# Attention pass: residual addition and row maximum as one accumulating VectorE instruction per tile

## The chip, the cores and the metric

One Trainium2 chip, one core. The metric is the device time of one execution in microseconds (us), the median of several runs. Lower is better. TensorE is the matrix engine, VectorE and ScalarE the elementwise ones, GpSimd and SyncE the other two; SBUF is the on-chip memory, PSUM the accumulator memory that matmuls write.

## The reference, cut to what matters

The whole program is one decoder layer over `x` of 16 sequences x 256 tokens x 256 channels: an RWKV-like time mixing and channel mixing, cross attention to a context of 120 positions (16 heads of 16), and a feed-forward block whose activations are quantised to 16 bits with one scale for the whole tensor. Two pieces touch the change:

```python
def layernorm(x, axis=-1, eps=1e-05):
    m = jnp.mean(x, axis=axis, keepdims=True)
    v = jnp.var(x, axis=axis, keepdims=True)
    return (x - m) / jnp.sqrt(v + eps)

def quantize_a16(x):
    amax = jnp.clip(jnp.max(jnp.abs(x)), 1e-08, None)
    scale = 32767.0 / amax
    return jnp.clip(jnp.round(x * scale), -32768.0, 32767.0) / scale

# attention of the normalised x to the context, added to x, then the feed-forward block:
x = x + attention(layernorm(x), ctx) @ Wo.T
h = layernorm(x)      # its largest magnitude sets quantize_a16's scale
```

The kernel takes the largest magnitude of the normalised `x` from each row's largest and smallest element and that row's mean and variance. So behind the attention it needs, for every token, the sum `x + attention`, its statistics, its maximum and its minimum.

## The kernel before, in words

`build` runs seven passes one after the other (prepare, time mix, channel mix, project, attention, hidden, output). Tokens lie on the 128 partitions: `xs` holds all of `x` as 32 tiles of 128 tokens x 256 channels in fp32, two tiles (`TILES`) to a sequence. Engines are programmed one by one, each with its own ordered list of instructions; semaphores order them against each other.

The attention pass (from L1163) runs over the 16 sequences b. What sets the order on each engine is written out by hand:

- TensorE (`step`, pairs p = 0 to 7): `scores(b + 2, p)` (L1339, the scores of four heads of one tile into one of two PSUM banks `a_ps_s`), `logits(b, p)` (L1353, `a_ps_p`); at p = 1 the transposes of the maxima (`a_ps_top`) and `weigh(b - 1, 1)`; at p = 5 `weigh(b, 0)` (L1369, `a_ps_a`); at the end `output(b - 1)` (L1378, the matmul with `w_o` into the one bank `a_ps_m`).
- ScalarE: the exponentials `a_probs` (L1238), and the inverse of their sums `a_rsum` by logarithm and exponential (L1230, L1232).
- VectorE (`step`, n = 0 to 7): `maxima(b + 2, n)` (L1257, the row maximum of each group of scores, `a_top`); at n = 1, behind that maximum, `rows_of_maxima(b + 1)` (L1278, a copy `a_top_t`) and `residual(b - 2)`; at n = 3 `normalise(b - 1, 1)` (L1284, `a_heads`); at the end `split(b + 2)` (L1266 to L1272) and `normalise(b, 0)`. For b = 14 and 15 there are no maxima and no split left. `residual(14)` and `residual(15)` stand behind the loop.

`a_ps_s` has two banks, so the scores of n wait for the maximum of n - 2: `scores(b + 2, 2)` and `(b + 2, 3)` wait for the maxima of n = 0 and 1, and `scores(b + 2, 4)` for that of n = 2, which on VectorE is the first one behind `residual`.

`residual(b)` is the block that the change edits. It waits for the semaphore `wo` (the output matmul), adds (L1289), signals `x`, and after waiting for `x` takes the statistics of each tile (`bn_stats`, L1293), the maximum of both tiles at once (L1294) and the minimum (L1295). `x` is also what the next `output` on TensorE waits for, since it overwrites `a_ps_m`. The statistics, `x_max` and `x_min` are read only in the next pass (the hidden pass, L131 and L1494).

Of the kernel before, what the change touches and what calls it, by code (L numbers as in the profile page):

```python
# [12 lines left out]
ALU = mybir.AluOpType  # L13
ACT = mybir.ActivationFunctionType
AX = mybir.AxisListType
# [19 lines left out]
NEG_HUGE = -1e38  # L35
# [7 lines left out]
def wait(eng, sem, g, per=1, k=0, back=0):  # L43

    if isinstance(g, int) and g < back:
        return
    eng.wait_ge(sem, (g - back) * per + (k + 1))  # L47


def within(g, count=G):  # L50

    return not isinstance(g, int) or 0 <= g < count
# [1095 lines left out]
TILES = T // P  # L1148
# [14 lines left out]
def attention_pass(nc, shared, dram):  # L1163

    with ExitStack() as stack:
        m = Memory(nc, stack, shared["whole"])
        xs, stats, values, x_max, x_min = (shared[n] for n in ("xs", "stats", "values", "x_max", "x_min"))
# [10 lines left out]
        ps_m, ps_top = m.ps("a_ps_m", [P, TILES, C]), m.ps("a_ps_top")  # L1178
        top_bank = ps_top[:].bitcast(BF16)
        s = {n: m.sem("a_" + n) for n in """top_in v_block  # L1180
            scores top top_split top_tr top_t logits probs sums ln rsum heads wo x""".split()}
# [3 lines left out]
        def part_of_top(part):  # L1185
            return top_parts[:, :, part * H:(part + 1) * H]

        with nc.Block() as block:
            @block.sync
            def _(sp):  # L1190
                def load(b):

                    wait(sp, s["logits"], b, PAIRS, PAIRS - 1, back=SLOTTED)
                    load_rows(sp, dram, q_pack[b % SLOTTED], k_pack[b % SLOTTED], b, rows_in[b % SLOTTED])

                def maxima_rows(b):

                    wait(sp, s["top_t"], b)
                    sp.dma_start(q_pack[b % SLOTTED][Q_ROWS:Q_ROWS + PARTS, :, :], top_t[:]).then_inc(s["top_in"], 16)

                load(LOADED_BEFORE)
                maxima_rows(0)
                for b in range(B):
                    if b + 1 < B:
                        maxima_rows(b + 1)
                    if b >= 1 and b + LOADED_BEFORE < B:
                        load(b + LOADED_BEFORE)
# [41 lines left out]
            @block.vector  # L1249
            def _(dve):  # L1250
                def maxima(b, n):

                    wait(dve, s["scores"], b, SCORES, n)
                    if n == 0:
                        wait(dve, s["top_split"], b, 4, 3, back=1)
                    quad, tile = n // TILES, n % TILES
                    dve.tensor_reduce(top[:, tile, quad * 4:quad * 4 + 4],  # L1257
                                      ps_s[n % 2][:, 0:4 * S2].rearrange("p (h s) -> p h s", h=4), AX.X, ALU.max,
                                      negate=True).then_inc(s["top"], 1)

                def split(b):

                    steps = 4
                    wait(dve, s["top"], b, SCORES, SCORES - 1)
                    wait(dve, s["top_tr"], b, back=1)
                    dve.tensor_copy(part_of_top(0), top[:]).then_inc(s["top_split"], 1)  # L1266
                    wait(dve, s["top_split"], b, steps, 0)
                    dve.tensor_tensor(top_rest[:], top[:], part_of_top(0), ALU.subtract).then_inc(s["top_split"], 1)
                    wait(dve, s["top_split"], b, steps, 1)
                    dve.tensor_copy(part_of_top(1), top_rest[:]).then_inc(s["top_split"], 1)  # L1270
                    wait(dve, s["top_split"], b, steps, 2)
                    dve.tensor_tensor(part_of_top(2), top_rest[:], part_of_top(1), ALU.subtract).then_inc(s["top_split"], 1)  # L1272

                def rows_of_maxima(b):
                    wait(dve, s["top_tr"], b)

                    wait(dve, s["top_in"], b, 16, 15, back=1)
                    dve.tensor_copy(top_t[:], top_bank[0:PARTS * H, 0:T]).then_inc(s["top_t"], 1)  # L1278

                def normalise(b, i, o):  # L1280

                    wait(dve, s["rsum"], b, OCTETS, o)
                    wait(dve, s["wo"], b, back=2)
                    dve.tensor_tensor(heads[i][:, o, :], ps_a[o][:, 0, :], rsum[:, o, :], ALU.mult).then_inc(s["heads"], 1)  # L1284

                def residual(b):
                    two = bass.ds(b * TILES, TILES)
                    wait(dve, s["wo"], b)
                    dve.tensor_tensor(xs[:, two, :], xs[:, two, :], ps_m[:], ALU.add).then_inc(s["x"], 1)  # L1289
                    for t in range(TILES):  # L1290
                        one = bass.ds(b * TILES + t, 1)
                        wait(dve, s["x"], b)
                        dve.bn_stats(stats[:, one, :], xs[:, one, :])  # L1293
                    dve.tensor_reduce(x_max[:, two], xs[:, two, :], AX.X, ALU.max)  # L1294
                    dve.tensor_reduce(x_min[:, two], xs[:, two, :], AX.X, ALU.min)  # L1295

                def step(b, i):
                    ahead = within(b + 2, B)
                    for n in range(SCORES):
                        if ahead:  # L1300
                            maxima(b + 2, n)
                        if n == 1:
                            if within(b + 1, B):
                                rows_of_maxima(b + 1)
                            if within(b - 2, B):
                                residual(b - 2)
                        if n == 3 and within(b - 1, B):
                            normalise(b - 1, 1 - i, 1)
                    if ahead:
                        split(b + 2)  # L1310
                    normalise(b, i, 0)

                for b in range(2):
                    for n in range(SCORES):
                        maxima(b, n)
                    split(b)
                    if b == 0:
                        rows_of_maxima(0)
                for b in range(B):
                    step(b, b % 2)  # L1320
                residual(B - 2)
                normalise(B - 1, (B - 1) % 2, 1)
                residual(B - 1)

            @block.tensor
# [471 lines left out]
```

## Time and profile before

| | us |
|---|---|
| three timed runs, median (lowest to highest) | 966.0 (963.84 to 966.41) |
| the profiled execution, its own time | 967.2 |
| span of that execution in the profile | 965.4 |
| TensorE busy | 786.4 |
| VectorE busy | 693.6 |
| ScalarE busy | 551.5 |

The span is what the profiler recorded from the first to the last instruction; the execution's own time lies 1.8 us above it. Busy times are sums over the span. A name such as `a_ps_s` is a tile of the attention pass (`a_`), in PSUM (`ps`); L and a number is a line of the kernel. The row of an instruction shows its start, its duration, and in brackets how long its engine had been idle and who ended that. Rows of VectorE overlap: an instruction may start before the row of the one ahead has ended.

### The profile page before, as it was taken

To read this page: it belongs to the slowest core of one execution; us is meant where nothing else is said; L and a number is where in the kernel's file an instruction comes from. 1 tells how busy PE (TensorE), PEld (TensorE's weight loads), DVE (VectorE), ACT (ScalarE), POOL (GpSimd) and SP (SyncE) were. 2 spreads that over 40 slices of the span, in tenths; PEclk is the share of its full clock that TensorE was granted. 3 is DMA by queue.
4 is the path that set the end of the run, shared out by engine and by line. 5 is a ranking of instruction groups with operands and counts; after the bars stand their busy time and mean duration, and the time that the engine had idled before them with its cause. 6 is when DMAs were issued, how large, how long until landed. Compare 5 with 4: busy or idle time off the path is not lost. (4 is left out here: it accounts for less than half of the span.)

```text
span 965.4 us, 14774 instructions
## 1 busy us (share of the span) xinstructions
PE 786.4 (81%) x5192; PEld 601.3 (62%) x5200; DVE 693.6 (72%) x1112; ACT 551.5 (57%) x867; POOL 128.4 (13%) x100
## 2 busy tenths in 40 slices
PE   4743999999739999999996766599989975984898
PEld 3632888888527788887786333366666642442897
DVE  1361799999867776776774593778887845995797
ACT  1444899987526544455531544255555543775994
POOL 2000000000021022221022980000000002330000
PEclk9975999999969999999998779599999996998899
DMA  9834000000020000000001759446566000000012
GB/s 240 174 62 50 1 1 1 1 1 1 0 98 1 1 1 0 0 0 0 0 0 52 183 118 229 113 83 117 101 121 123 9 2 6 1 0 0 22 66 88
DMA packets 48728, 49.88 MB, mean 52 GB/s; under 512 B 16315, under 2 KB 44987, under 8 KB 46779
## 3 DMA queue, kind: packets, MB, share of 16 engines
q1 hardware_dynamic: 48675, 49.18, 23.2%
q8 instruction: 32, 0.52, 0.2%
q14 instruction: 21, 0.17, 0.1%
HBM read 33.37 MB, written 15.40 MB: 51 GB/s over the span
## 5 line engine op out<-in xcount | busy, mean ns | idle before, releaser
L866 PE MATMUL c_ps_h<-c_xk,c_wk 128*128 128x512 f32 x384 | 97.7, 404 | 18.9 <-DVE c_xk L805 9.5
L1257 DVE TENSOR_REDUCE a_top<-a_ps_s 128x4 f32<-128x480 f32 x128 | 78.2, 652 | 28.3 <-PE a_ps_s L1339 26.8
L866 PEld LDWEIGHTS c_ps_h<-c_xk,c_wk 128*128 128x128 f32 x384 | 69.8, 191 | 44.6 <-DVE c_square L831 20.8
L874 PE MATMUL c_ps_o<-c_wv,c_squares 128*128 128x256 f32 x768 | 94.2, 284 | 0.0
L1238 ACT ACTIVATE a_probs<-a_ps_p 120x512 f32<-120x512 f32 x128 | 70.1, 590 | 40.6 <-PE a_ps_p L1353 40.4
L874 PEld LDWEIGHTS c_ps_o<-c_wv,c_squares 128*128 128x128 f32 x768 | 92.7, 192 | 0.1
L1685 PE MATMUL o_ps<-w_out,o_hi 128*128 128x256 f32 x256 | 63.6, 289 | 15.9 <-DVE o_lo L1653 15.8
L1339 PE MATMUL a_ps_s<-k_pack,q_pack 97*128 97x120 bf16 x512 | 52.7, 232 | 26.9 <-DVE a_top L1257 14.2
L758 ACT ACTIVATE c_square<-c_ps_h 128x512 f32<-128x512 f32 x64 | 38.3, 598 | 60.9 <-PE c_ps_h L866 58.2
L1339 PEld LDWEIGHTS a_ps_s<-k_pack,q_pack 97*128 97x128 bf16 x512 | 35.8, 104 | 49.9 <-issue 23.8
L1685 PE MATMUL o_ps<-w_out,o_lo 128*128 128x256 f32 x256 | 62.6, 286 | 0.0
L1685 PEld LDWEIGHTS o_ps<-w_out,o_hi 128*128 128x128 f32 x256 | 49.9, 195 | 17.8 <-DVE o_lo L1653 17.8
L1480 ACT ACTIVATE hidden<-h_ps_h,h_b_in,h_back 128x512 f32 (+1 forms) x64 | 48.4, 784 | 17.2 <-PE h_ps_h L1561 14.9
L831 DVE TENSOR_TENSOR c_square<-c_square,c_ps_h 128x512 f32<-128x512 f32 x64 | 43.3, 685 | 17.4 <-ACT c_square L758 15.2
L1561 PE MATMUL h_ps_h<-h_lo,w_in 128*128 128x512 bf16 x128 | 50.0, 391 | 2.2 <-DVE h_lo L1519 1.8
L1353 PE MATMUL a_ps_p<-q_pack,k_pack 100*120 100x256 bf16 x256 | 50.2, 282 | 1.9 <-ACT a_probs L1238 1.7
L1685 PEld LDWEIGHTS o_ps<-w_out,o_lo 128*128 128x128 f32 x256 | 49.9, 195 | 0.0
L1561 PE MATMUL h_ps_h<-h_hi,w_in 128*128 128x512 bf16 x120 | 46.8, 390 | 2.9 <-DVE h_lo L1519 2.9
L1653 DVE SCALAR_TENSOR_TENSOR o_lo<-hidden,out_back,o_hi 128x512 fp32r<-128x512 f32 (+1 forms) x64 | 43.8, 747 | 7.1 <-ACT o_hi L1625 7.1
L1532 DVE TENSOR_REDUCE h_largest<-hidden 128x1 f32<-128x512 f32 (+1 forms) x64 | 41.4, 680 | 9.5 <-ACT hidden L1480 9.3
L835 DVE TENSOR_TENSOR c_squares<-c_square,c_squares 128x512 fp32r<-128x512 f32 x64 | 43.9, 686 | 1.9 <-ACT c_squares L763 1.0
L763 ACT ACTIVATE c_squares<-c_square 128x512 fp32r<-128x512 f32 x64 | 40.0, 625 | 5.3 <-DVE c_square L831 5.3
(261 smaller groups left out, 1808.0 us busy)
## 6 DMA issues: line engine op xcount, KB each, us to landing
q_parts<-p_q_parts SPq DMA_DIRECT2D x48, 128.0 KB, 3.8
q_pack<-q_parts SPq DMA_DIRECT2D x16, 384.0 KB, 5.1
xs<-in_x SPq DMA_DIRECT2D x4, 1024.0 KB, 13.6
q_pack<-q_parts SPq DMA_DIRECT2D x16, 256.0 KB, 5.9
out<-xs SPq DMA_DIRECT2D x16, 256.0 KB, 2.2
k_parts<-s_k_parts SPq DMA_DIRECT2D x12, 240.0 KB, 7.7
k_pack<-k_parts SPq DMA_DIRECT2D x16, 180.0 KB, 5.4
q_pack<-q_parts SPq DMA_DIRECT2D x16, 128.0 KB, 6.1
```

What stands on the lines that cost most here:

```text
L831: dve.tensor_tensor(square[:, k % 4, :], square[:, k % 4, :], ps_h[k % 2][:], ALU.mult).then_inc(s["square"], 1)
L835: dve.tensor_tensor(squares[1][:, k - 1, :], square[:, (k - 1) % 4, :], squares[0][:, k - 1, :].bitcast(F32), ALU.subtract).then_inc(s["lo ...
L866: last = pe.matmul(ps_h[h % 2][:], w_k[w_part][:, k, h * P:(h + 1) * P], k_parts[x_part][:, k, :], start=(n == 0 and k == 0), stop=(n == l ...
L874: last = pe.matmul(banks[j // 2][:, (j % 2) * C:(j % 2 + 1) * C], acts[:, k, j * P:(j + 1) * P], weight[:, k, :], start=(n == 0 and k == 0 ...
L1238: act.activation(probs[:, p, :], ps_p[p % 2][0:S2, :], ACT.Exp, scale=HD ** -0.5).then_inc(s["probs"], 1)
L1257: dve.tensor_reduce(top[:, tile, quad * 4:quad * 4 + 4], ps_s[n % 2][:, 0:4 * S2].rearrange("p (h s) -> p h s", h=4), AX.X, ALU.max, negat ...
L1339: last = pe.matmul(ps_s[n % 2][:, j * S2:(j + 1) * S2], q_pack[i][0:Q_ROWS, h, tile * P:(tile + 1) * P], k_pack[i][0:Q_ROWS, h, :], start= ...
L1353: last = pe.matmul(ps_p[p % 2][0:S2, j * T:(j + 1) * T], k_pack[i][0:ALL_ROWS, h, :], q_pack[i][0:ALL_ROWS, h, :], start=True, stop=True)
L1480: act.activation(hidden[:, h, bass.ds(g * GN, GN)], ps_h[h % 4][:], ACT.Gelu, bias=b_in[:, h:h + 1], scale=back[:, h:h + 1]).then_inc(s["g ...
L1561: last = pe.matmul(ps_h[h % 4][:], w_in[:, k, h * P:(h + 1) * P], part[:, k, :], start=(k == 0 and n == 0), stop=(k == CC - 1 and n == 1))
L1653: dve.scalar_tensor_tensor(lo[:, h, :], levels(g, h, h + 1).rearrange("p o t -> p (o t)"), out_back[:, h:h + 1], hi[:, h, :].bitcast(F32), ...
L1685: last = pe.matmul(ps_o[i][t // 2][:, t % 2, :], piece[:, h, t * P:(t + 1) * P], w_out[:, h, :], start=(h == 0 and n == 0 and t % 2 == 0), ...
```

## The change: what it does, and the diff

For each of a sequence's two tiles, one `tensor_tensor_reduce` computes (xs + ps_m) x 1.0, writes it to `xs`, and keeps the running maximum, seeded with -1e38, which goes to `x_max`. The separate maximum over both tiles is gone. The signal `x` stands on the second of the two. Statistics and minimum are as before. The values computed are the same.

```diff
                 def residual(b):
                     two = bass.ds(b * TILES, TILES)
                     wait(dve, s["wo"], b)
-                    dve.tensor_tensor(xs[:, two, :], xs[:, two, :], ps_m[:], ALU.add).then_inc(s["x"], 1)
+                    for t in range(TILES):
+                        one = bass.ds(b * TILES + t, 1)
+                        last = dve.tensor_tensor_reduce(xs[:, one, :], xs[:, one, :], ps_m[:, t:t + 1, :], 1.0, NEG_HUGE, ALU.add, ALU.max,
+                                                        x_max[:, one])
+                    last.then_inc(s["x"], 1)
                     for t in range(TILES):
                         one = bass.ds(b * TILES + t, 1)
                         wait(dve, s["x"], b)
                         dve.bn_stats(stats[:, one, :], xs[:, one, :])
-                    dve.tensor_reduce(x_max[:, two], xs[:, two, :], AX.X, ALU.max)
                     dve.tensor_reduce(x_min[:, two], xs[:, two, :], AX.X, ALU.min)
```

How VectorE's list stands around the first residual block (b = 0), before the change; `[waits ...]` names the semaphores that an instruction waits for, and a 128x4 or 128x2 is the output of a reduction:

```order
L1257 TENSOR_REDUCE a_top<-a_ps_s 128x4 [waits a_scores]
L1278 COPY a_top_t<-a_ps_top 48x256 [waits a_top_in,a_top_tr]
L1289 TENSOR_TENSOR xs<-xs,a_ps_m 128x512 [waits a_wo]
L1293 BN_STATS stats<-xs 128x6 [waits a_x] x2
L1294 TENSOR_REDUCE x_max<-xs 128x2
L1295 TENSOR_REDUCE x_min<-xs 128x2
L1257 TENSOR_REDUCE a_top<-a_ps_s 128x4 [waits a_scores] x2
```

And the same place of VectorE's list with the change (lines below the edit are 3 higher):

```order
L1257 TENSOR_REDUCE a_top<-a_ps_s 128x4 [waits a_scores]
L1278 COPY a_top_t<-a_ps_top 48x256 [waits a_top_in,a_top_tr]
L1291 ISA xs,x_max<-xs,a_ps_m 128x256 [waits a_wo]
L1291 ISA x_max 128x1
L1291 ISA xs,x_max<-xs,a_ps_m 128x256
L1291 ISA x_max 128x1
L1297 BN_STATS stats<-xs 128x6 [waits a_x] x2
L1298 TENSOR_REDUCE x_min<-xs 128x2
L1257 TENSOR_REDUCE a_top<-a_ps_s 128x4 [waits a_scores] x2
```

The accumulating instruction is two entries of the list: one over 128x256 elements, and one that writes the single value per partition to `x_max`. Two entries (addition and maximum) have become four. Nothing else moved: the other fifteen blocks differ in the same way, and the lists of the other engines are as before.

## Rows read from the trace of the kernel before

**Rows 1.** The page's head: span, and busy time of each engine

```profile
span 965.4 us, 14774 instructions
PE 786.4 (81%) x5192; PEld 601.3 (62%) x5200; DVE 693.6 (72%) x1112; ACT 551.5 (57%) x867; POOL 128.4 (13%) x100
```

**Rows 2.** Waits, 645 to 770 us: total us, times, longest us

```profile
DVE a_top L1257 <- PE a_ps_s L1339: 18.2, 20, 1.4
PE a_ps_s L1339 <- DVE a_top L1257: 12.3, 12, 1.0
```

**Rows 3.** Timeline of VectorE (DVE), one residual block: start us, us, instruction

```profile
687.76 0.67 DVE L1289 TENSOR_TENSOR xs<-xs,a_ps_m 128x512 f32<-128x512 f32 x1
688.46 0.75 DVE L1293 BATCH_NORM_STATS2 stats<-xs 128x6 f32<-128x256 f32 x2
689.13 0.67 DVE L1294 TENSOR_REDUCE x_max<-xs 128x2 f32<-128x512 f32 x1
689.71 0.68 DVE L1295 TENSOR_REDUCE x_min<-xs 128x2 f32<-128x512 f32 x1
690.31 1.21 DVE L1257 TENSOR_REDUCE a_top<-a_ps_s 128x4 f32<-128x480 f32 x2
```

**Rows 4.** Timeline of TensorE (PE) from that block to the next release

```profile
689.39 0.38 PE L1339 MATMUL a_ps_s<-k_pack,q_pack 97*128 97x120 bf16 x4
...
691.01 0.38 PE L1339 MATMUL a_ps_s<-k_pack,q_pack 97*128 97x120 bf16 x4 [1.03 <-DVE a_top L1257]
...
694.85 1.89 PE L1378 MATMUL a_ps_m<-w_o,a_heads 128*128 128x256 f32 x8
...
696.58 0.38 PE L1339 MATMUL a_ps_s<-k_pack,q_pack 97*128 97x120 bf16 x4
...
696.99 1.22 DVE L1257 TENSOR_REDUCE a_top<-a_ps_s 128x4 f32<-128x480 f32 x2 [0.15 <-PE a_ps_s L1339]
...
701.59 0.38 PE L1339 MATMUL a_ps_s<-k_pack,q_pack 97*128 97x120 bf16 x4 [1.03 <-DVE a_top L1257]
```

**Rows 5.** Timeline of ScalarE (ACT) and VectorE at the pass's end

```profile
790.89 0.42 ACT L1232 ACTIVATE a_rsum<-a_rsum 128x256 f32<-128x256 f32 x1
791.34 0.42 DVE L1284 TENSOR_TENSOR a_heads<-a_ps_a,a_rsum 128x256 f32<-128x256 f32 x1
...
795.82 0.68 DVE L1295 TENSOR_REDUCE x_min<-xs 128x2 f32<-128x512 f32 x1
...
796.80 0.21 DVE L131 TENSOR_TENSOR h_small<-stats 128x32 f32<-128x32 f32 x1 [0.30 <-PEq L1188]
```

**Rows 6.** Groups by line, 560 to 830 us: busy us, mean ns | idle before

```profile
L1293 DVE BATCH_NORM_STATS2 stats<-xs 128x6 f32<-128x256 f32 x32 | 12.0, 418 | 0.5
...
L1289 DVE TENSOR_TENSOR xs<-xs,a_ps_m 128x512 f32<-128x512 f32 x16 | 10.8, 673 | 4.1 <-PE a_ps_m L1378 4.1
L1294 DVE TENSOR_REDUCE x_max<-xs 128x2 f32<-128x512 f32 x16 | 10.7, 669 | 0.0
```

**Rows 7.** Groups by line and form, whole span, VectorE alone

```profile
L1653 DVE SCALAR_TENSOR_TENSOR o_lo<-hidden,out_back,o_hi 128x512 fp32r<-128x512 f32 x48 | 32.9, 747 | 0.0
...
L521 DVE TENSOR_TENSOR_SCAN t_top<-decay_row,t_ps_k 128x1024 f32<-128x1024 f32 x8 | 18.3, 2284 | 11.3 <-PE t_ps_k L601 11.3
...
L541 DVE TENSOR_TENSOR t_ev<-t_e_new,t_ps_v 128x1024 f32<-128x1024 f32 x8 | 9.7, 1218 | 2.6 <-ACT t_e_new L484 2.6
```

**Rows 8.** Timeline of VectorE, short instructions of the project pass

```profile
566.07 0.17 DVE L1072 TENSOR_SCALAR out_back<-p_largest 128x8 f32<-128x8 f32 x1
566.28 0.20 DVE L1073 RECIPROCAL p_scale<-p_largest 128x8 f32<-128x8 f32 x1
566.52 0.17 DVE L1074 TENSOR_SCALAR p_scale<-p_scale 128x8 f32<-128x8 f32 x1
566.60 0.69 DVE L1079 COPY p_xt<-p_ps_t 128x512 f32<-128x512 f32 x1
```

**Rows 9.** Busy time by stretch; behind the engines: granted clock, DMA share, GB/s

```profile
645.00:770.00 125.00, 112.65 (x1448) 77.88 (x1441) 104.31 (x236) 68.87 (x143) 4.83 (x12) 1.00 0.53 97
```

## The prediction, on record before the changed kernel ran

> **What bounds the kernel now.** The span is 965.4 us with TensorE busy 81% and VectorE 72% [rows 1], but those shares are means over six passes. The chain that ended last covers only the output pass, so it says nothing of the attention pass that the change touches. I therefore took the list of who waited for whom, over the steady steps of that pass, and then the timeline of one step.
>
> The list [rows 2] has two lines that matter. TensorE stood idle 12.3 us in 12 stalls before the score matmuls, each time until a row maximum `a_top` on VectorE: 1.03 us per step. And VectorE stood idle 18.2 us until scores arrived. So the two engines wait for each other in turn, once each per step, and neither is "the" bound. The timeline shows the loop [rows 3, 4]. The first score group of a step starts on TensorE at 696.58. VectorE follows with two maxima at 696.99, and after them come the copy of the transposed maxima and the whole residual block. Rows 3 show that block one step earlier: addition at 687.76, statistics at 688.46, maximum at 689.13, minimum at 689.71, and the next maxima `a_top` at 690.31. Only when that maximum is out does TensorE go on, at 691.01, and it says so itself: 1.03 us idle, released by `a_top` of L1257. The step is 10.58 us (TensorE's release at 701.59 less the one at 691.01): 5.57 us on TensorE from 691.01 to 696.58 and 5.01 us through VectorE from 696.58 to 701.59. **The residual block, 2.55 us from 687.76 to 690.31, lies entirely in the second part.** What it gains, the step gains, until another wait takes over. TensorE finished its earlier scores at 689.39 + 0.38 = 689.77, so VectorE's next maxima have their data some 0.5 us before it asks for them, and TensorE has 1.03 us of idle time to give back. A gain under about 0.5 us a step meets nothing.
>
> How many steps have this? Those where scores of sequence b+2 are still made: residuals 0 to 11, twelve of the sixteen, as the twelve stalls say. Residuals 12, 13 and 14 are followed by `a_heads`, which waits for ScalarE's inverse of the sums: for residual 14, the exponential ends at 790.89 + 0.42 = 791.31 and `a_heads` starts at 791.34 [rows 5], so nothing is gained there. Residual 15 is the tail: its minimum ends at 796.50 and the next pass starts VectorE at 796.80 [rows 5]. All of a saving shows there. **Thirteen places.**
>
> **The change, part by part.** Per sequence one 128x512 addition and one 128x512 maximum go; two pairs come, each of a 128x256 accumulating instruction and a one-element read of the accumulator (the order of VectorE's instructions shows it). Statistics and minimum stay. No DMA, no other engine's instruction and no semaphore is added. The signal `x` now comes at the end of the second pair.
>
> What goes. A row's duration is not its cost on the engine, since the next instruction starts before the row ends; I take start to start. Addition to first statistics, a wait on `x` included: 688.46 - 687.76 = 0.70 us. Maximum to minimum: 0.58 us [rows 3]. Together 1.28 us.
>
> What comes. No row of the kernel has an accumulating instruction, so I bound it.
> - Main instruction, 128x256: the two statistics, same size, take 0.67 us from the first's start to the maximum [rows 3], 0.335 each. I take this, since the rows of ordinary instructions agree among themselves: 418 ns for the statistics and 0.42 us for `a_heads` (256 elements, one source in PSUM as here), 673 ns for the addition of 512, 1218 ns for a multiplication of 1024 [rows 5 to 7], some 150 ns and 1.04 ns an element.
> - Read of the accumulator: the nearest row is the 8-element instruction at 566.52, behind which the next one starts at 566.60 [rows 8], 0.08 us. The low end is nothing; the high end is the same kind of row when its successor must wait for its end, 566.28 - 566.07 = 0.21 us [rows 8]. The first read has a successor that waits for nothing, so 0.08. Behind the second stands the wait on `x`, so 0.21.
>
> Pair to first statistics: 0.335 + 0.08 + 0.335 + 0.21 = 0.96 us, in place of 0.70. The block goes from 2.55 to 2.55 + 0.26 - 0.58 = 2.23 us: **0.32 us saved**, 13 times, 4.2 us. Hidden at no price: the semaphore that the next output matmul waits for comes 0.26 us later, but the first of them starts at 694.85 [rows 4], 7 us behind the addition at 687.76.
>
> The profiled execution took 967.2 us around its span of 965.4; it becomes 963.0. The three timed runs have a median of 966.0, 1.2 less, so I forecast **961.8 us**. TensorE's granted clock is 1.00 through these steps [rows 9], 2.4 GHz, and shorter idle gives it no cause to fall. A measurement of this kernel can tell about 0.3%, 2.9 us, from no change; that is a saving of 0.22 us a step, a pair that signals within 1.06 us.
>
> The best case: the read costs nothing, and the signal leaves with the main instruction. Then 0.335 + 0.42 + 0.04 = 0.80 us (0.42 for a whole 256-element row, 0.04 from a row's end to a waiting successor, 566.28 less 566.07 + 0.17), a saving of 0.48 and 13 x 0.48 = 6.2 us: 959.8.
>
> **Rivals.**
>
> *A, the pair is serial (no change).* A read of a result that leaves the pipeline last might start only when the main instruction is over, and the second main instruction only after the read. Each pair of rows then costs 0.42 + 0.04 + 0.17 + 0.04 = 0.67, together 1.34 us, 0.64 more than now, against 0.58 saved: 0.06 us lost, in 14 places (residual 14 has 0.03 us of slack and would now be late), 0.8 us: 966.8. Against it speak the overlapping rows, among them the short one at 566.52 whose row is 0.17 us long and whose successor starts after 0.08 [rows 8]. For it, that none of them hands a result to its successor inside the engine. A rule speaks for this rival too. The Trainium skill, "VectorE: DVE Perf Modes", section "The DRAIN you can't avoid", says that the next operation does not start until the pipeline has emptied, and its rules for authors advise fewer operations rather than fusion. By that rule four instructions in place of two would give just this result, 966.8. The trace does not agree with it in general: the second of two statistics starts about 0.335 us after the first although each row is 418 ns long [rows 3, 6].
>
> *B, the accumulating form runs at a slower pace (slower).* This is one mechanism: a running result that each element must wait for. The scans of the time-mix pass are such instructions, and take 2284 ns for 1024 elements where an ordinary two-source instruction takes 1218 [rows 7]: 1.04 ns more an element, 0.27 us on 256. The two main instructions then cost 0.54 us more, the step loses 0.54 - 0.32 = 0.22 us, 14 times, 3.1 us: 969.1. With A's serial reads on top, 0.54 + 0.06 = 0.60, 14 times, 8.4 us: 974.4. It decides from an extra 0.32 us per step on. Against: reductions keep a running result too, and 128x512 maxima take 669 ns, no more than an addition [rows 6]. The Trainium skill, "Vector Engine (DVE) Microarchitecture Reference", section "Points that are easy to get wrong", says that the scalar-tensor-tensor form halves its throughput with two non-bf16 sources in SBUF; by it the same 969.1 would come if both sources lay there, and since the second lies in PSUM it leaves the forecast alone. The output pass has that form with two such sources at 747 ns for 512 elements [rows 7], no halving, though without an accumulator.
>
> *C, the block is faster but the step isn't.* The idle 1.03 us could be filled by another wait, for the exponentials or for the maxima rows that a DMA brings. Against it, rows 2 stand in a list in which TensorE waits for no other engine through these 125 us. Only the tail would gain: 965.7.
>
> **How the numbers follow.** Forecast 0.57, A 0.22, B 0.15, C 0.06. Faster by over 0.3%: nearly all of the forecast's chance less what a read of up to 0.2 us would take, 0.53. Within 0.3%: A, C, that rest, and the light form of B in part, 0.33. Slower: the remainder of B, and noise on A, 0.14. The range runs from the best case, 959.8, over A and C to the light form of B, 969.1; outside lie the heavy form of B and some of the scatter.
>
> **What would show it.** Right: rows of about 0.42 us for the two main instructions, starts some 0.41 us apart with the read between; first statistics 0.96 us behind the first of them; block 2.23 us; TensorE's stall before the scores 0.70 in place of 1.03 us; step 10.25 us. A: starts 0.67 us apart, block 2.6 us. B: rows of 0.69 us, block at 2.77 us or more, a stall over 1.2 us. C: the block shorter, the step still 10.57 us, and a new line in the list of waits. The prediction is wrong if the steps don't shorten by about the block, or if anything outside the attention pass changes by over 1 us.

## The result, and the profile after

| | before | changed |
|---|---|---|
| median of 11 runs each, us (lowest to highest) | 966.1 (963.8 to 970.5) | 958.9 (955.4 to 965.1) |
| ratio, with its 95% interval | | 0.9927 [0.9899, 0.9954] |
| profiled execution: own time, span | 967.2, 965.4 | 964.0, 962.2 |

The change makes the kernel 0.7% faster: 7.2 us by the medians. The forecast was 961.8 us, in a range from 959.8. The direction was right, and the gain was larger than the forecast and than its best case.

The page's head after (as [rows 1]):

```profile
span 962.2 us, 14806 instructions
PE 783.9 (81%) x5192; PEld 601.8 (63%) x5200; DVE 687.0 (71%) x1144; ACT 551.2 (57%) x867; POOL 128.5 (13%) x100
```

VectorE has 32 instructions more and is busy 6.6 us less. The residual block of one step and the start of the next one, in the timeline of VectorE (start us, us, instruction; it answers to [rows 3]):

```profile
689.14 0.40 DVE L1291 CUSTOM_DVE_ANT_0 xs<-xs,a_ps_m 128x256 f32<-128x256 f32 x1
689.48 0.07 DVE L1291 DVE_READ_ACCUMULATOR2_ANT x_max<- 128x1 f32 x1
689.48 0.41 DVE L1291 CUSTOM_DVE_ANT_0 xs<-xs,a_ps_m 128x256 f32<-128x256 f32 x1
689.82 0.07 DVE L1291 DVE_READ_ACCUMULATOR2_ANT x_max<- 128x1 f32 x1
689.93 0.75 DVE L1297 BATCH_NORM_STATS2 stats<-xs 128x6 f32<-128x256 f32 x2
690.60 0.67 DVE L1298 TENSOR_REDUCE x_min<-xs 128x2 f32<-128x512 f32 x1
691.18 1.21 DVE L1257 TENSOR_REDUCE a_top<-a_ps_s 128x4 f32<-128x480 f32 x2
...
699.21 0.40 DVE L1291 CUSTOM_DVE_ANT_0 xs<-xs,a_ps_m 128x256 f32<-128x256 f32 x1
```

Read the second and third lines together. The read of the accumulator and the next accumulating instruction start at the same time, 689.48, which is 0.34 us behind the first one, what a 256-element instruction costs anyway. **The read takes nothing.** Its row is 0.07 us long, ends at 689.55, and lies within the end of the main instruction's row (689.14 + 0.40 = 689.54). The second read ends at 689.89, together with the second main row (689.48 + 0.41), and the statistics, which wait for that signal, start at 689.93. So they start 0.79 us behind the block's start, where I had 0.96. The block takes 691.18 - 689.14 = 2.04 us in place of 2.55, and the step 699.21 - 689.14 = 10.07 in place of 10.57.

Who waited for whom, 645 to 766 us (total us, times, longest us; as [rows 2]):

```profile
DVE a_top L1257 <- PE a_ps_s L1342: 20.5, 25, 1.5
...
PE a_ps_s L1342 <- DVE a_top L1257: 6.2, 12, 0.5
```

TensorE's twelve stalls before the scores shrank from 1.03 to 0.52 us each. What the block lost, TensorE got back, and no other wait took its place. The tail, VectorE at the end of the pass (as [rows 5]):

```profile
791.17 0.42 DVE L1291 CUSTOM_DVE_ANT_0 xs<-xs,a_ps_m 128x256 f32<-128x256 f32 x1 [2.09 <-PE a_ps_m L1381]
...
792.64 0.67 DVE L1298 TENSOR_REDUCE x_min<-xs 128x2 f32<-128x512 f32 x1
793.61 0.22 DVE L131 TENSOR_TENSOR h_small<-stats 128x32 f32<-128x32 f32 x1 [0.30 <-PEq L1188]
```

From the last block's start to the next pass it is 2.44 us; before, 2.95 us (793.85 to 796.80). The three blocks ahead of the last are followed by ScalarE's inverse of the sums, as forecast, and gained nothing: from the starts of blocks 12, 13 and 14 to the next one it is 8.18, 8.83 and 5.27 us in both traces.

The span of this one profile is only 3.2 us shorter, because the stretch ahead of the changed pass took longer in this execution. The first and last of the maxima L1257 (behind the colon: duration ns min/median/max, first and last start us) and the next pass's first instruction, before:

```profile
L1257 DVE TENSOR_REDUCE a_top<-a_ps_s x128: 646/649/659, 612.0 to 769.0; 128x4 f32<-128x480 f32 x128
L131 DVE TENSOR_TENSOR h_small<-stats x1: 215/215/215, 796.8 to 796.8; 128x32 f32<-128x32 f32 x1
```

and after:

```profile
L1257 DVE TENSOR_REDUCE a_top<-a_ps_s x128: 643/648/658, 615.3 to 766.3; 128x4 f32<-128x480 f32 x128
L131 DVE TENSOR_TENSOR h_small<-stats x1: 218/218/218, 793.6 to 793.6; 128x32 f32<-128x32 f32 x1
```

The attention pass began 3.3 us later and took 178.3 us in place of 184.8: **6.5 us saved**. Ahead of it nothing was changed; over all profiles of this study its start lies anywhere from 607.3 to 615.8 us. I therefore read every experiment below by its step and by this length of the pass, first maximum to L131, and use the medians only for the total. The span behind the pass is 168.6 us in both; over all profiles it lies between 167.7 and 169.3 us, which no edit explains.

### The profile page after: what moved, and what is told of

It is laid out like the page before. It is cut to its first block and busy times, and to the rows that moved or that the text cites. A ratio compares the mean times of both kernels' runs of the same rounds, so it can differ in the third digit from the quotient of the medians.

```text
span 962.2 us, 14806 instructions
## 1 busy us (share of the span) xinstructions
PE 783.9 (81%) x5192; PEld 601.8 (63%) x5200; DVE 687.0 (71%) x1144; ACT 551.2 (57%) x867; POOL 128.5 (13%) x100
## 5 line engine op out<-in xcount | busy, mean ns | idle before, releaser
L1257 DVE TENSOR_REDUCE a_top<-a_ps_s 128x4 f32<-128x480 f32 x128 | 78.1, 651 | 28.4 <-PE a_ps_s L1342 27.5
```

Source lines behind the costliest of these rows:

```text
L1257: dve.tensor_reduce(top[:, tile, quad * 4:quad * 4 + 4], ps_s[n % 2][:, 0:4 * S2].rearrange("p (h s) -> p h s", h=4), AX.X, ALU.max, negat ...
```

## The experiments

A job below is a set of runs made together, the kernel before among them. My theory once the result was seen: the block stands on the loop between VectorE and TensorE, what it loses the step loses, and the read of the accumulator costs nothing. The rivals: the gain comes from splitting the addition; the read does cost, and the accumulating form makes up for it; a part arises outside the pass; the move to another place would do as much.

**1. The addition split in two, nothing fused** (edit against the kernel before).

```diff
-                    dve.tensor_tensor(xs[:, two, :], xs[:, two, :], ps_m[:], ALU.add).then_inc(s["x"], 1)
+                    for t in range(TILES):
+                        one = bass.ds(b * TILES + t, 1)
+                        last = dve.tensor_tensor(xs[:, one, :], xs[:, one, :], ps_m[:, t:t + 1, :], ALU.add)
+                    last.then_inc(s["x"], 1)
```

> The addition alone in two, one plain 128x256 tensor_tensor per tile, the signal on the second; the maximum over both tiles kept. My theory (the gain comes from the maximum's 0.58 us that falls away, splitting itself costs): second addition 0.335 us behind the first, first statistics 0.79 us behind the first addition (0.70 before), block 2.64 us in place of 2.55, step 10.66 us in place of 10.57, stall of TensorE before the scores 1.12 us. Rival (the gain comes from splitting): block under 2.55 us and a shorter step.

VectorE's timeline, one block and the next one's start:

```profile
687.69 0.73 DVE L1291 TENSOR_TENSOR xs<-xs,a_ps_m 128x256 f32<-128x256 f32 x2
688.46 0.76 DVE L1296 BATCH_NORM_STATS2 stats<-xs 128x6 f32<-128x256 f32 x2
...
690.31 1.21 DVE L1257 TENSOR_REDUCE a_top<-a_ps_s 128x4 f32<-128x480 f32 x2
...
698.33 0.73 DVE L1291 TENSOR_TENSOR xs<-xs,a_ps_m 128x256 f32<-128x256 f32 x2
```

Statistics 0.77 us behind the first addition, block 2.62 us, step 10.64 us, pass 185.9 us; the one execution took 967.35 us. Splitting costs 0.07 us a step, and the rival falls. 0.77 us is also what the fused pair takes within 0.02 us.

**2. The accumulating instruction, its accumulator never read.** Here the maximum comes from the separate reduction again. This edit and those of experiments 3, 4, 6 and 7 are against the changed kernel.

```diff
-                        last = dve.tensor_tensor_reduce(xs[:, one, :], xs[:, one, :], ps_m[:, t:t + 1, :], 1.0, NEG_HUGE, ALU.add, ALU.max,
-                                                        x_max[:, one])
+                        last = dve._custom_dve(bass._DVE_TTR_OPS[(ALU.add, ALU.max)], out=xs[:, one, :], in0=xs[:, one, :],
+                                               in1=ps_m[:, t:t + 1, :], s0=NEG_HUGE, s1=1.0)
...
+                    dve.tensor_reduce(x_max[:, two], xs[:, two, :], AX.X, ALU.max)
```

> The accumulating instruction per tile, but its accumulator isn't read out; the maximum comes from the separate reduction as before. To be held against the run that keeps both reads and the reduction. My theory (a read costs no time of its own): block 2.64 us, the same as with the reads, within 0.02 us. Rival (a read costs 0.07 us each, its row's length, and something else made up for it): 0.07 to 0.15 us shorter than with the reads.

```profile
688.15 0.73 DVE L1291 CUSTOM_DVE_ANT_0 xs<-xs,a_ps_m 128x256 f32<-128x256 f32 x2
688.92 0.75 DVE L1297 BATCH_NORM_STATS2 stats<-xs 128x6 f32<-128x256 f32 x2
...
690.77 1.21 DVE L1257 TENSOR_REDUCE a_top<-a_ps_s 128x4 f32<-128x480 f32 x2
...
698.79 0.73 DVE L1291 CUSTOM_DVE_ANT_0 xs<-xs,a_ps_m 128x256 f32<-128x256 f32 x2
```

The same rows as with plain additions: 0.77 us, 2.62 us, step 10.64 us, pass 186.0 us (one execution, 967.61 us). The form with a running maximum runs at the pace of a plain addition; 32 plain ones of 128x256 had a median row of 405 ns, these 406.

**3. With the reads, and the maximum kept.**

```diff
                         dve.bn_stats(stats[:, one, :], xs[:, one, :])
+                    dve.tensor_reduce(x_max[:, two], xs[:, two, :], AX.X, ALU.max)
                     dve.tensor_reduce(x_min[:, two], xs[:, two, :], AX.X, ALU.min)
```

> The changed kernel with the separate maximum put back behind the statistics (it writes the same values once more). My theory (step follows the block one to one, reads are free): block 2.04 + 0.58 = 2.62 us, step 10.64 us, stall of TensorE 1.10 us, and a time 0.07 us in 14 places above the kernel before, 967 us, no gain left. Rival (part of the measured gain comes from outside the block or from the accumulating form in itself): the time stays clearly below that of the kernel before, say 963 us or less.

```profile
690.94 0.40 DVE L1291 CUSTOM_DVE_ANT_0 xs<-xs,a_ps_m 128x256 f32<-128x256 f32 x1
...
691.73 0.75 DVE L1297 BATCH_NORM_STATS2 stats<-xs 128x6 f32<-128x256 f32 x2
...
693.58 1.21 DVE L1257 TENSOR_REDUCE a_top<-a_ps_s 128x4 f32<-128x480 f32 x2
...
701.60 0.40 DVE L1291 CUSTOM_DVE_ANT_0 xs<-xs,a_ps_m 128x256 f32<-128x256 f32 x1
```

Statistics at 0.79 us, block 2.64 us, step 10.66 us. Against experiment 2, two reads cost 0.02 us together; the pass takes 186.0 us in both. The median is 967.7 us against 967.4, ratio 0.9994 [0.9977, 1.0011]: with the maximum back, all of the gain is gone. From the first statistics to the next maxima it is 1.85 us here and in the kernel before, 1.25 in the changed kernel. So the gain is the 0.60 us that the separate maximum took in the block, less the 0.09 by which the statistics start later (0.79 in place of 0.70), and no gain clear of the noise comes from the accumulating form in itself or from elsewhere.

**4. The minimum left out too.** How far would the loop follow?

```diff
-                    dve.tensor_reduce(x_min[:, two], xs[:, two, :], AX.X, ALU.min)
...
+                dve.memset(x_min[:], 0.0)
                 for b in range(2):
```

> The changed kernel without the minimum of both tiles: x_min is set to 0 once and not computed. TensorE has 0.52 us of stall left, the minimum takes 0.58 us. My theory: the stall goes to nothing and caps the gain, step 10.07 - 0.52 = 9.55 us, and the tail gains the full 0.58: 12 x 0.52 + 0.58 = 6.8 us below the changed kernel, 952 us. Rival (another wait takes over earlier, the exponentials or the maxima rows): step above 9.7 us and a new line in the list of waits, a gain under 5 us.

All engines' timeline around one block (PEld is TensorE's loading of weights, ACT ScalarE):

```profile
692.84 0.40 DVE L1291 CUSTOM_DVE_ANT_0 xs<-xs,a_ps_m 128x256 f32<-128x256 f32 x1
...
694.03 0.38 PE L1342 MATMUL a_ps_s<-k_pack,q_pack 97*128 97x120 bf16 x4
...
694.45 1.22 DVE L1257 TENSOR_REDUCE a_top<-a_ps_s 128x4 f32<-128x480 f32 x2
...
694.90 2.18 ACT L1238 ACTIVATE a_probs<-a_ps_p 120x512 f32<-120x512 f32 x4
...
695.16 0.22 PEld L1342 LDWEIGHTS a_ps_s<-k_pack,q_pack 97*128 97x128 bf16 x4 [0.34 <-DVE a_top L1257]
695.17 0.38 PE L1342 MATMUL a_ps_s<-k_pack,q_pack 97*128 97x120 bf16 x4
...
695.53 0.43 PE L1356 MATMUL a_ps_p<-q_pack,k_pack 100*120 100x256 bf16 x2
```

The first of those four exponentials by itself:

```profile
694.90 0.58 ACT L1238 ACTIVATE a_probs<-a_ps_p 120x512 f32<-120x512 f32 x1
```

The same place in the changed kernel:

```profile
691.89 0.39 PE L1342 MATMUL a_ps_s<-k_pack,q_pack 97*128 97x120 bf16 x4 [0.52 <-DVE a_top L1257]
...
692.11 0.39 PE L1356 MATMUL a_ps_p<-q_pack,k_pack 100*120 100x256 bf16 x2
...
692.53 1.16 ACT L1238 ACTIVATE a_probs<-a_ps_p 120x512 f32<-120x512 f32 x2 [0.26 <-PE a_ps_p L1356]
```

and ScalarE's row there in the kernel before:

```profile
691.65 1.16 ACT L1238 ACTIVATE a_probs<-a_ps_p 120x512 f32<-120x512 f32 x2 [0.76 <-PE a_ps_p L1353]
```

Step 9.76 us (the next block starts at 702.60), not 9.55; pass 174.2 us; median 956.5 us, ratio 0.9900 [0.9866, 0.9934]. **My expectation was wrong in the cap.** The block is now over before TensorE has delivered: its scores start at 694.03, and VectorE's next maximum, at 694.45, waits for them and no longer for VectorE's own work. The score matmuls behind that maximum stand still for only 0.1 us more (the 0.34 in the row is the weight load's idle time, not the matmuls').

What holds the loop now is the exponentials. The logits `a_ps_p` have two banks too, so they wait for the exponential of two groups before. It ends at 694.90 + 0.58 = 695.48, and the logits start at 695.53, 0.36 us behind the scores ahead of them; in the changed kernel that was 0.22 us. Twice in every step of this run the logits' weight load starts 0.05 us behind the end of an exponential, and nowhere in the steps of the kernel before or of the changed one. ScalarE's rows say how much there was to give: it stood idle 0.76 us at this place in the kernel before and 0.26 us in the changed one, and here it runs its four exponentials without a pause. An earlier maximum would not help, since these logits would start no earlier. This is read from the rows; no run shortened the exponentials.

Of a saving of 0.58 us the step takes 0.31, in all 0.81 of the 1.03 us that TensorE had been idle. So the rival was right in size and cause: the step is above 9.7 us, the exponentials took over, their line `PEld a_ps_p <- ACT a_probs` stands in the list of waits (0.3 us in 2 stalls; the rest are just too short to be listed), and the median lies some 3 us below the changed kernel's.

**5. The changed kernel again**, in two jobs of experiments 6 and 7.

> The changed kernel once more, to see what part of the measured gain the attention pass accounts for. My theory: only the pass gains, and its gain is the same in every execution: 178.3 us from its first maximum on VectorE to the start of the next pass (184.9 before), 6.6 us. The median then lies 6 to 7 us below that of the kernel before, and where the profiled execution's gain differs, the start of the pass lies elsewhere (615.3 against 612.0 us in the two profiles). Rival (a part of the gain arises outside the pass): the pass gains 6.6 us again but the median over 7.5 us.

> The changed kernel in the same job, for comparison. The gain against the kernel before: 6.6 to 7.1 us by the attention pass of the two profiles so far; my theory is a median 6 to 8 us below.

Medians 959.4 against 967.9 us, ratio 0.9915 [0.9889, 0.9940], and 959.7 against 967.3, ratio 0.9921 [0.9896, 0.9946]. Their pass, for the first of the two:

```profile
L1257 DVE TENSOR_REDUCE a_top<-a_ps_s x128: 644/647/659, 607.3 to 757.7; 128x4 f32<-128x480 f32 x128
L131 DVE TENSOR_TENSOR h_small<-stats x1: 216/216/216, 785.0 to 785.0; 128x32 f32<-128x32 f32 x1
```

177.7 us, and 177.5 in the other. So the pass gains 6.5 to 7.3 us over three profiles. The 0.8 us between them lie ahead of the first residual block, where nothing was changed. From the start of that block to L131 all three profiles of the changed kernel show 144.73 us (648.88 to 793.61, 640.25 to 784.98, 645.07 to 789.80), and the kernel before 151.35 us (645.45 to 796.80). **What the edit is worth is therefore 6.6 us**, the same in every profile. The medians say 7.2, 8.5 and 7.6, two of them past the 7.5 that I had set for the rival, with intervals that reach from 4.4 to 10.7. A part of a microsecond outside these blocks can't be excluded by them, and stays open; no profile shows an edit's effect there.

**6. A signal per tile.**

```diff
-                        last = dve.tensor_tensor_reduce(xs[:, one, :], xs[:, one, :], ps_m[:, t:t + 1, :], 1.0, NEG_HUGE, ALU.add, ALU.max,
-                                                        x_max[:, one])
-                    last.then_inc(s["x"], 1)
+                        dve.tensor_tensor_reduce(xs[:, one, :], xs[:, one, :], ps_m[:, t:t + 1, :], 1.0, NEG_HUGE, ALU.add, ALU.max,
+                                                 x_max[:, one]).then_inc(s["x"], 1)
...
-                        wait(dve, s["x"], b)
+                        wait(dve, s["x"], b, TILES, t)
...
-                    wait(pe, s["x"], b, back=1)
+                    wait(pe, s["x"], b, TILES, TILES - 1, back=1)
```

> The changed kernel, but each accumulating instruction signals x itself and each tile's statistics wait for their own signal. My theory (the first statistics now start 0.79 us behind the first accumulating instruction only because they wait for the second one's end): 0.69 us, block 1.94 us, step 9.97 us, 13 x 0.10 = 1.3 us below the changed kernel. Rival (the start is set by the read of the accumulator, not by the signal): still 0.79 us, step 10.07 us, no gain.

```profile
698.63 0.40 DVE L1291 CUSTOM_DVE_ANT_0 xs<-xs,a_ps_m 128x256 f32<-128x256 f32 x1
698.97 0.07 DVE L1291 DVE_READ_ACCUMULATOR2_ANT x_max<- 128x1 f32 x1
698.97 0.41 DVE L1291 CUSTOM_DVE_ANT_0 xs<-xs,a_ps_m 128x256 f32<-128x256 f32 x1
699.31 0.07 DVE L1291 DVE_READ_ACCUMULATOR2_ANT x_max<- 128x1 f32 x1
699.31 0.74 DVE L1296 BATCH_NORM_STATS2 stats<-xs 128x6 f32<-128x256 f32 x2
...
700.56 1.21 DVE L1257 TENSOR_REDUCE a_top<-a_ps_s 128x4 f32<-128x480 f32 x2
```

Now the statistics too start together with the read ahead of them, 0.68 us behind the block's start: a read is free in front of both kinds of instruction that stood behind it here, as long as the one behind doesn't wait. Block 1.93 us, step 9.94 us (the next block starts at 708.57), pass 176.2 us. The 0.11 us of the changed kernel were the signal's. The total, 959.2 against 967.9 us with 0.9895 [0.9867, 0.9924], can't be told from the changed kernel's.

**7. The block moved to where VectorE is idle**, behind the maximum of n = 5, with the fused pair and with the old block; and the fused one with the signals of experiment 6.

```diff
                             if within(b + 1, B):
                                 rows_of_maxima(b + 1)
-                            if within(b - 2, B):
-                                residual(b - 2)
                         if n == 3 and within(b - 1, B):
                             normalise(b - 1, 1 - i, 1)
+                        if n == 5 and within(b - 2, B):
+                            residual(b - 2)
```

> The changed kernel with the residual block moved behind the maximum of n = 5, where VectorE waits 1.42 us for scores each step. My theory (only the place between the second and the third maximum is on the loop): the block vanishes from the loop, the step goes to the 9.76 us that the run without the minimum showed, where TensorE's own chain of scores, maximum, scores limits; the last four residuals as in the changed kernel. Below the kernel before by 12 x 0.81 + 0.51 = 10.2 us, about 956 us. Rival (the block delays the maxima of n = 6 and 7 by 2.04 - 1.42 = 0.6 us and with them the split and the next step): step 10.1 us or more, no gain over the changed kernel.

> The kernel before (separate addition and maximum) with its residual block moved to the same place. My theory (the fused instruction is worth something only where its block is on the loop): step 9.76 us as with the fused block, and only the tail differs, by 0.51 us: 9.7 us below the kernel before. Rival (the longer block, 2.55 us against 1.42 us of idle time, delays the next step): step over 9.9 us, and a gain of the fused form of 12 times that difference.

> The fused block behind the maximum of n = 5 once more, against the changed kernel in the same job. My theory: the attention pass takes 173.8 us again (178 in the changed kernel), so the median lies some 4 us below that of the changed kernel. Rival (what the pass gains is lost in the scatter of the pass ahead of it): the two cannot be told apart.

> Both edits together: the block behind n = 5, and a signal per tile. My theory (off the loop a shorter block is worth nothing in the steps): step 9.76 us as with the move alone, 0.1 us less in the tail, a time the same as with the move alone. Rival (the block still delays the next step a little): step 9.7 us or less, 1 us and more gained.

The medians are of 4 to 6 runs, those of the kernel before of 11:

| | step, us | pass, us | median, us (kernel before in the job) | ratio |
|---|---|---|---|---|
| changed kernel, two jobs | 10.07 | 177.7, 177.5 | 959.4 (967.9), 959.7 (967.3) | 0.9915, 0.9921 |
| fused block moved, two jobs | 9.76 | 173.8, 174.2 | 957.0 (967.9), 955.8 (967.3) | 0.9881 [0.9853, 0.9909], 0.9880 [0.9853, 0.9907] |
| old block moved | 9.81 | 175.5 | 958.9 (967.9) | 0.9897 [0.9869, 0.9925] |
| fused, moved, signal per tile | 9.76 | 174.4 | 956.8 (967.3) | 0.9897 [0.9868, 0.9925] |

The fused block moved:

```profile
697.04 0.18 PEld L1356 LDWEIGHTS a_ps_p<-q_pack,k_pack 100*120 100x120 bf16 x2 [0.15 <-ACT a_probs L1238]
...
698.56 0.41 DVE L1291 CUSTOM_DVE_ANT_0 xs<-xs,a_ps_m 128x256 f32<-128x256 f32 x1
...
708.32 0.41 DVE L1291 CUSTOM_DVE_ANT_0 xs<-xs,a_ps_m 128x256 f32<-128x256 f32 x1
```

and the old one moved:

```profile
697.47 0.18 PEld L1353 LDWEIGHTS a_ps_p<-q_pack,k_pack 100*120 100x120 bf16 x2 [0.15 <-ACT a_probs L1238]
...
698.99 0.67 DVE L1289 TENSOR_TENSOR xs<-xs,a_ps_m 128x512 f32<-128x512 f32 x1
...
708.80 0.68 DVE L1289 TENSOR_TENSOR xs<-xs,a_ps_m 128x512 f32<-128x512 f32 x1
```

Both steps are at the 9.76 us of experiment 4 or 0.05 above it, and in both the logits wait for the exponentials as they did there (not for TensorE's round of scores, maximum, scores, as I had expected). With the old block moved, the 0.05 us arise at the start of a step, where TensorE's transposes of the maxima start at 693.88 and VectorE's split, which they wait for, ends at 693.64 + 0.19 = 693.83; with the fused block it ends well ahead of them. So the fusion that is worth 0.50 us a step on the loop is worth 0.05 off it. The two passes differ by 1.3 to 1.7 us: some 0.6 in these steps, 0.5 where the loop runs out (from block 11 to block 12, 8.13 against 7.66 us) and 0.5 in the tail, where the block is exposed in either order. I had expected the tail's alone.

The move alone, without any fused instruction, shortens the pass more than the change does (175.5 us against 177.5 to 178.3); the medians of the same job, 958.9 and 959.4, can't tell the two apart. Both together give the shortest pass of the versions that compute everything: 3 to 4 us less than the changed kernel, with medians 2.4 and 4.0 us lower in the same jobs (the intervals of the ratios still overlap). The signal per tile adds nothing once the block is off the loop.

## Why the prediction was wrong in size

- **The place was right.** Twelve steps and the tail: TensorE's twelve stalls each lost 0.51 us, the last block 0.51, the three blocks ahead of it nothing. (The shares of busy time are means over seven passes, not six; nothing hangs on it.) Step and block moved together in experiments 1 to 3 and 6, in both directions.
- **The main instruction was right**: 0.335 us forecast, 0.34 measured, rows of 0.40 to 0.41 us.
- **The step that failed is "Read of the accumulator".** I took it from the nearest short row: 0.08 us for the first, and 0.21 us, the time until a waiting successor starts, for the second. Measured: nothing for the first and 0.11 for the second, all but 0.02 of which is the signal's way from the main instruction's end, as the same pair without reads shows (0.77 us against 0.79). I had put the second read's own length behind the main instruction; it lies inside that instruction's end. So the pair to the statistics is 0.79 us in place of 0.96, which makes the saving 0.49 in place of 0.32. Measured, it is 0.51, since the separate maximum had cost the block 0.60 us and not 0.58. And 13 x 0.51 = 6.6 us, in place of 4.2, is what the stretch from the first block to the next pass lost.
- **The best case was the truth, and drawn too tight.** "0.80 us" in it is what the rows show (0.79). It gave 6.2 us and 959.8; the remaining microsecond to the median of 958.9 is in part the 0.03 us that it lacks in each of 13 places, for the rest within the scatter of a median of 11 runs, whose interval is over 5 us wide. A range whose low end is the exact best case of one mechanism leaves none for that.
- **Rival A, serial pairs,** didn't come: the starts are 0.34 us apart, not 0.67. The rule of the Trainium skill that the prediction names ("VectorE: DVE Perf Modes", section "The DRAIN you can't avoid") would have given no gain. Its first sentences don't fit here, as the starts 0.34 us apart with rows of 0.40 us show; but the same paragraph ends "A next op that is not held starts earlier", which the prediction left out and which these rows agree with. No run here shows what would hold one.
- **Rival B, a slower form,** didn't come: 406 ns against 405 for plain additions. The scans were the wrong relative. Whether the form slows with both sources in SBUF wasn't tried.
- **Rival C, another wait,** came only behind the change's reach, and it was the one named first, the exponentials: beyond 0.81 us a step they hold the loop (experiments 4 and 7). "Under about 0.5 us meets nothing" held with room to spare. It was read from the end of the second score group (689.77), but the first of the two maxima needs only the first group, whose matmuls start at 688.95 and take 0.38 us: its data lay ready 0.98 us ahead. The limit near 0.8 us stood in ScalarE's row of the kernel before, idle for 0.76 us.

## What to carry to other kernels

Fusing a reduction into the elementwise instruction ahead of it saved nearly the whole reduction here, since the read-out of the accumulator hides in the main instruction's end; but only a block that stands on the loop is worth it. So find in the timeline which instructions lie between two releases of the waiting engine, and see first whether the block can go where its engine is idle: that alone shortened the pass more here. And where a stall is to be given back, look at the idle time of every other engine that the waiting one depends on (here ScalarE's 0.76 us beside TensorE's 1.03): the smallest, not the largest, showed about where the saving ended.

## What the runs showed of the hardware that was not expected

The read of the accumulator starts in the same hundredth of a microsecond as the instruction behind it in VectorE's list (689.48 and 689.48, 699.31 and 699.31), unless that one waits; its row is 73 to 84 ns long. All 32 of each in the changed kernel, with their durations in ns (min/median/max):

```profile
L1291 DVE CUSTOM_DVE_ANT_0 xs<-xs,a_ps_m x32: 402/407/422, 648.9 to 791.5; 128x256 f32<-128x256 f32 x32
L1291 DVE DVE_READ_ACCUMULATOR2_ANT x_max<- x32: 73/74/84, 649.2 to 791.9; 128x1 f32 x32
```
